# Down product of a two-network layer: Wo high and low as one moving operand of 512 columns, partial sums added outside TensorE

**Trace summary.** The page is one execution under the profiler, slowest core; times in us unless marked ns, Lnnn a source line. Parts: engine busy times, 40 slices in busy tenths (PEclk is TensorE's granted clock), DMA queues, the critical chain, the costliest instruction groups (busy, mean ns, idle before and its releaser), DMA issues.

```text
span 299.7 us, 6629 instructions
## 1 busy us (share of the span) xinstructions
PE 295.5 (99%) x2444; PEld 294.9 (98%) x2444; DVE 213.2 (71%) x401; ACT 171.7 (57%) x278; POOL 21.1 (7%) x38
## 2 busy tenths in 40 slices
PE   8999999999999999999999999999999999999996
PEld 7999999999999999999999999999999999999996
DVE  2799968985578846697378874698646985578635
ACT  3797637862577424964358734586237762576531
POOL 0004220000100001000110001100020000100010
PEclk9999999999999999999999999999999999999999
DMA  5999576732545243550635515364163432210001
GB/s 155 303 360 293 128 227 172 248 130 66 146 125 190 70 137 73 173 185 27 161 84 161 189 26 148 76 205 141 35 172 108 147 133 54 86 37 0 2 1 35
DMA packets 47151, 39.02 MB, mean 130 GB/s; under 512 B 15396, under 2 KB 38820, under 8 KB 47140
## 3 DMA queue, kind: packets, MB, share of 16 engines
q1 hardware_dynamic: 46468, 38.02, 42.4%
q0 software_dynamic: 256, 0.52, 0.9%
q10 hardware_dynamic: 416, 0.33, 0.4%
HBM read 34.93 MB, written 3.93 MB: 130 GB/s over the span
## 4 chain that ended last, share of the span: by engine, by line
PE 97%; DMA 1%; SPq 0%; issue 0%; DVE 0%; DVEq 0%
PE up_lin L729 31%; PE up_gate L729 31%; PE down L739 15%; PE spare L739 8%; PE front L739 8%; PE front L701 4%; DMA T_sb<-in_L_cond_T_dram 1%; PE down L799 1%; DMA steps_sb<-in_itok_B_dram 0%; PE spare L701 0%; SPq L289 0%; SPq L292 0%; PE up_lin L774 0%; DVE out_sb L674 0%; PE spare L790 0%
## 5 line engine op out<-in xcount | busy, mean ns | idle before, releaser
L729 PE MATMUL up_gate<-hT_split,wi_split 128*128 128x256 f32 x768 | 102.7, 283 | 0.0
L729 PE MATMUL up_lin<-hT_split,wi_split 128*128 128x256 f32 x768 | 102.6, 283 | 0.0
L729 PEld LDWEIGHTS up_lin<-hT_split,wi_split 128*128 128x128 f32 x768 | 96.8, 192 | 0.0
L729 PEld LDWEIGHTS up_gate<-hT_split,wi_split 128*128 128x128 f32 x768 | 96.7, 192 | 0.0
L612 DVE TENSOR_TENSOR prod<-up_lin,prod 128x512 f32<-128x512 f32 x64 | 44.2, 690 | 35.2 <-PE up_lin L729 28.0
L483 ACT ACTIVATE prod<-up_gate 128x512 f32<-128x512 f32 x64 | 38.3, 598 | 50.9 <-PE up_gate L729 45.0
L739 PE MATMUL down<-wo_split,prod_split 128*128 128x256 f32 x384 | 47.5, 283 | 0.0
L739 PEld LDWEIGHTS down<-wo_split,prod_split 128*128 128x128 f32 x384 | 46.7, 192 | 0.0
L471 ACT CAST prod_split<-prod 128x512 fp32r<-128x512 f32 x64 | 39.2, 613 | 9.0 <-DVE prod L612 9.0
L597 DVE TENSOR_TENSOR prod_split<-prod,prod_split 128x512 fp32r<-128x512 f32 x64 | 43.7, 682 | 0.7
L583 DVE TENSOR_TENSOR wi_split<-raw,wi_split 128x1024 fp32r<-128x1024 f32 x32 | 38.8, 1212 | 1.3 <-ACT wi_split L460 1.2
(11 more groups left out here) (70 smaller groups left out, 164.8 us busy)
## 6 DMA issues: line engine op xcount, KB each, us to landing
raw<-in_L_cond_Wi_dram SPq DMA_DIRECT2D x32, 512.0 KB, 4.1
raw<-in_L_cond_Wo_dram SPq DMA_DIRECT2D x16, 512.0 KB, 4.1
raw<-in_L_cond_sWi_dram SPq DMA_DIRECT2D x8, 256.0 KB, 6.2
out_dram<-out_sb SPq DMA_DIRECT2D x16, 128.0 KB, 1.7
x_sb<-in_x_dram SPq DMA_DIRECT2D x7, 256.0 KB, 2.8
h_spill<-h_blocks SPq DMA_DIRECT2D x28, 64.0 KB, 1.8
hT_blocks<-h_spill SPq DMA_DIRECT2D x7, 256.0 KB, 2.9
T_blocks<-in_L_cond_T_dram SPq DMA_DIRECT2D x48, 32.0 KB, 2.2
```

The lines of the kernel that those rows point to most:

```text
L729: last = nc.tensor.matmul(bank[:, j, :], wi_split[m][:, net, l, c, f * P:(f + 1) * P], hT_split[:, r, c, :], start=i == 0, stop=i == len(t ...
```

**Old kernel.**

| what | before |
|---|---|
| time, median of 3 runs | 301.88 us |
| profiled execution: its own time / its span | 301.54 us / 299.7 us |
| TensorE matmul busy | 295.5 us (99% of the span) |
| VectorE busy | 213.2 us (71%) |
| ScalarE busy | 171.7 us (57%) |
| chain that ended last | PE 97%, DMA 1% |
| of it the down product (banks down, spare, front) | 15% + 8% + 8% |
| granted TensorE clock, all slices | 9 tenths or more (mean 1.0) |

**Reference program.**

```python
# x: (8, 256, 256); per batch: one T of 100, one expert of 5; D = 256, F = 1024
h = x + einsum('bij,bjk->bik', T[steps - 1], x)
def _gated_ffn(x, wi0, wi1, wo):
    return gelu(x @ wi0, approximate=True) * (x @ wi1) @ wo
share_out  = _gated_ffn(h, sWi0, sWi1, sWo)
expert_out = _gated_ffn(h, Wi0[label], Wi1[label], Wo[label])     # label per batch
gate_in = concatenate([expert_out[:, 0], share_out[:, 0]], axis=-1)
weights = softmax(relu(gate_in @ g0) @ g1, axis=-1)
out = h + expert_out * weights[:, 0] + share_out * weights[:, 1]
```

**Patch.** In a down chunk the product of the high part of the activations with Wo high and with Wo low becomes one matmul of 512 columns into both halves of a bank; the low part of the activations times Wo high goes on into the first half. Each of the four chunks of a batch has a bank for itself. ScalarE copies the second half of the bank to SBUF and VectorE adds it to the first. The expert's chunks of the last batch stay as they were. In the middle and last batches the splits of five of the six weight pieces come one up tile later; TensorE's wait for h (`h_done`) moves from the second shared chunk to the second expert chunk.

```diff
         def down_bank(net, c):
-            return ((down[0], front), (down[1], spare))[net][c][:, 0, :]
+            return ((down[0], spare), (down[1], front))[net][c]
...
-            return {t: [(b + 1, k)] for t, k in ((0, 0), (1, 1), (2, 2), (3, 3), (4, 4), (6, 5))}
+            return {t: [(b + 1, k)] for t, k in ((1, 0), (2, 1), (3, 2), (4, 3), (5, 4), (6, 5))}
...
+        def one_part(kind, net):
+            return kind == "last" and net == EXPERT
...
# gpsimd
-                    pool.wait_ge(row_done, 2 * b + i + 1)
-                    nc.gpsimd.partition_broadcast(gate_half(gate_in, net), gate_half(gate_row[0:1], net), P
+                    pool.wait_ge((shared_summed, expert_summed)[i][0], b + 1)
+                    nc.gpsimd.partition_broadcast(gate_half(gate_in, net), net_sum[0:1, net, 0, :], P
...
# scalar
+            def copy_small(b, net, c):
+                act.wait_ge((down_shared_ready, down_ready)[net][c], b + 1)
+                if c > 0:
+                    act.wait_ge((shared_summed, expert_summed)[net][c - 1], b + 1)
+                else:
+                    wait(act, (shared_summed, expert_summed)[net][SC - 1], b)
+                nc.scalar.copy(net_small[:, net, :], down_bank(net, c)[:, 1, :]
+                               ).then_inc((shared_small, expert_small)[net][c], 1)
...
-                act.wait_ge(down_shared_ready, SC * b + 1)
-                nc.scalar.copy(gate_half(gate_row, SHARED), down_bank(SHARED, 0)[0:1, :]).then_inc(row_done, 1)
-                if kind == "first":
-                    hT_hi(b + 1)
-                act.wait_ge(down_ready[0], b + 1)
-                nc.scalar.copy(gate_half(gate_row, EXPERT), down_bank(EXPERT, 0)[0:1, :]).then_inc(row_done, 1)
+                for net in (SHARED, EXPERT):
+                    if one_part(kind, net):
+                        act.wait_ge(down_ready[0], b + 1)
+                        nc.scalar.copy(net_sum[0:1, net, 0, :], down_bank(net, 0)[0:1, 0, :]).then_inc(expert_summed[0], 1)
+                    else:
+                        copy_small(b, net, 0)
+                    if kind == "first" and net == SHARED:
+                        hT_hi(b + 1)
                 if kind == "middle":
                     hT_hi(b + 1)
                 wait(act, exp_warm_done, b)
                 nc.scalar.activation(act_warm[:, :], ones[:, :], ACT.Exp).then_inc(exp_warm_done, 1)
+                copy_small(b, SHARED, 1)
                 act.wait_ge(shift_done, b + 1)
                 nc.scalar.activation(lexp[:, :], lshift[:, :], ACT.Exp, accum_out=lsum[:, :]).then_inc(exp_done, 1)
+                if not one_part(kind, EXPERT):
+                    copy_small(b, EXPERT, 1)
...
# vector
+            def sum_parts(b, net, c):
+                dve.wait_ge((shared_small, expert_small)[net][c], b + 1)
+                nc.vector.tensor_tensor(net_sum[:, net, c, :], down_bank(net, c)[:, 0, :], net_small[:, net, :], ALU.add
+                                        ).then_inc((shared_summed, expert_summed)[net][c], 1)
...
+                    if not one_part(kind, net):
+                        sum_parts(b, net, 0)
                     dve.wait_ge(gate_in_ready, 2 * b + i + 1)
...
                 nc.vector.tensor_scalar(lshift[:, :], logits[:, :], lmax[:, :], None, ALU.subtract).then_inc(shift_done, 1)
+                sum_parts(b, SHARED, 1)
                 dve.wait_ge(exp_done, b + 1)
...
+                        if c > 0:
+                            sum_parts(b, EXPERT, c)
+                        dve.wait_ge(expert_summed[c], b + 1)
+                        expert = net_sum[:, EXPERT, c, :]
...
# tensor
-                wait(pe, part_done, SC * b - SC)
+                wait(pe, final_done[1], b - 1)
...
             def down_chunk(kind, c, net):
-                terms = [(f, l, r) for f in range(FC) for l, r in PASSES]
-                for i, (f, l, r) in enumerate(terms):
...
-                    last = nc.tensor.matmul(down_bank(net, c), prod_split[:, net, l, f, c * P:(c + 1) * P],
-                                            wo_split[:, net, r, f, :], start=i == 0, stop=i == len(terms) - 1)
+                bank = down_bank(net, c)
+                for f in range(FC):
...
+                    hi, lo = (prod_split[:, net, l, f, c * P:(c + 1) * P] for l in (HI, LO))
+                    if one_part(kind, net):
+                        nc.tensor.matmul(bank[:, 0, :], hi, wo_split[:, net, HI, f, :], start=f == 0, stop=False)
+                        nc.tensor.matmul(bank[:, 0, :], hi, wo_split[:, net, LO, f, :], start=False, stop=False)
+                    else:
+                        nc.tensor.matmul(bank[:, :, :], hi, wo_split[:, net, :, f, :], start=f == 0, stop=False)
+                    last = nc.tensor.matmul(bank[:, 0, :], lo, wo_split[:, net, HI, f, :], start=False,
+                                            stop=f == FC - 1)
                 return last
...
                 down_chunk(kind, 0, EXPERT).then_inc(down_ready[0], 1)
                 if kind != "first":
-                    if kind != "last":
-                        pe.wait_ge(h_done, b + 1)
-                    down_chunk(kind, 1, SHARED).then_inc(down_shared_ready, 1)
+                    down_chunk(kind, 1, SHARED).then_inc(down_shared_ready[1], 1)
+                if kind != "last":
+                    pe.wait_ge(h_done, b + 1)
                 down_chunk(kind, 1, EXPERT).then_inc(down_ready[1], 1)
```

More of the change, by code:

```diff
@@ L92, in conditioned_residual_kernel @@
         g0T_sb = sb("g0T_sb", [P, DC, 2 * D])
-        gate_row = sb("gate_row", [1, 2 * D])
         gate_in = sb("gate_in", [P, 2 * D])
@@ L107, in conditioned_residual_kernel @@
         wgt = sb("wgt", [P, 2])
-        part = sb("part", [P, SC, D])
+        net_sum = sb("net_sum", [P, 2, SC, D])
+        net_small = sb("net_small", [P, 2, D])
+        part = net_sum[:, SHARED]
         out_sb = sb("out_sb", [P, SC, D])
@@ L147, in conditioned_residual_kernel @@
         hT_ready, hT_hi_done, hT_lo_done = sem("hT_ready"), sem("hT_hi_done"), sem("hT_lo_done")
+        down_shared_ready = [sem(f"down_shared{c}_ready") for c in range(SC)]
         gate_ready, lin_ready = sem("gate_ready"), sem("lin_ready")
+        shared_small = [sem(f"shared{c}_small") for c in range(SC)]
+        expert_small = [sem(f"expert{c}_small") for c in range(SC)]
+        shared_summed = [sem(f"shared{c}_summed") for c in range(SC)]
+        expert_summed = [sem(f"expert{c}_summed") for c in range(SC)]
         gelu_done, prod_done = sem("gelu_done"), sem("prod_done")
@@ L157, in conditioned_residual_kernel @@
             ("hT_lo_done", hT_lo_done))}
-        down_shared_ready, z_added = sem("down_shared_ready"), sem("z_added")
-        row_done, gate_in_ready = sem("row_done"), sem("gate_in_ready")
+        z_added = sem("z_added")
+        gate_in_ready = sem("gate_in_ready")
         z_done, z_relu_done, l_part_done = sem("z_done"), sem("z_relu_done"), sem("l_part_done")
@@ L665, in batch @@
                 for c in range(SC):
-                    dve.wait_ge(down_shared_ready, SC * (b + 1))
-                    nc.vector.scalar_tensor_tensor(out=part[:, c, :], in0=down_bank(SHARED, c), scalar=wgt[:, 1:2],
+                    dve.wait_ge(shared_summed[c], b + 1)
+                    nc.vector.scalar_tensor_tensor(out=part[:, c, :], in0=net_sum[:, SHARED, c, :], scalar=wgt[:, 1:2],
                                                    in1=h_keep[:, c, :], op0=ALU.mult, op1=ALU.add
@@ L670, in batch @@
                 for c in range(SC):
+                    if one_part(kind, EXPERT):
+                        dve.wait_ge(down_ready[c], b + 1)
+                        expert = down_bank(EXPERT, c)[:, 0, :]
+                    else:
[3 more added lines that the diff above has]
+                        expert = net_sum[:, EXPERT, c, :]
                     dve.wait_ge(part_done, SC * b + c + 1)
-                    dve.wait_ge(down_ready[c], b + 1)
                     wait(dve, out_stored[c], 16 * b)
-                    nc.vector.scalar_tensor_tensor(out=out_sb[:, c, :], in0=down_bank(EXPERT, c), scalar=wgt[:, 0:1],
+                    nc.vector.scalar_tensor_tensor(out=out_sb[:, c, :], in0=expert, scalar=wgt[:, 0:1],
                                                    in1=part[:, c, :], op0=ALU.mult, op1=ALU.add
@@ L733, in down_chunk @@
             def down_chunk(kind, c, net):
-                terms = [(f, l, r) for f in range(FC) for l, r in PASSES]
-                for i, (f, l, r) in enumerate(terms):
-                    if kind == "first" and c == 0 and i % (len(terms) // 2) == 0:
+                bank = down_bank(net, c)
+                for f in range(FC):
+                    if kind == "first" and c == 0 and f % FPH == 0:
                         pe.wait_ge(piece_split[WO[f // FPH]], 2 if net == EXPERT else 1)
-                    last = nc.tensor.matmul(down_bank(net, c), prod_split[:, net, l, f, c * P:(c + 1) * P],
```

(15 more changed lines are left out.)

**After the run.** The kernel needs nearly the same time, 0.45% less.

The changed kernel takes 300.35 us (median of six runs, 300.04 to 301.08) against 301.85 us for the kernel before: 1.50 us less, ratio 0.9955 with a 95% interval of 0.9945 to 0.9965. The forecast was 298.9 us, 3.0 us less. The profiled execution took 300.32 us, its span is 298.4 us.

A forecast was written before the change was run, and what follows sets the result against it. TensorE was taken to set the end nearly everywhere, busy 295.5 of 299.7 us. From 301.9 us, 3.2 saved on matmuls and 0.2 added for the tail gave 298.9 us, range 296.4 to 300.2.

The forecast's parts named there:

- 240 x 13.3 ns = 3.2 us: Down product on TensorE: 240 merged pairs each save a fixed 13.3 ns per matmul, 3.2 us in all, on the path.
- the 13.3 ns might be the weight load showing through: Down matmuls: 512 columns would hide the weight load whole, saving 240 x 26.7 = 6.4 us, about 295.7 us; no separate chance.
- the columns alone might set the price: Down matmuls: 512 columns cost 240 ns, saving nothing; longer tail and brief TensorE hold give 302.6 us; slower side's chance 0.08.
- copies and sums stay off the path: ScalarE copy 0.36 us, VectorE sum about 0.48; about 1.5 us remain before TensorE's next batch, so it should not wait.
- the longer tail costs 0.2 us: Last batch, VectorE: second shared chunk's sum between shift and reciprocal delays the final output by 0.1 to 0.2 us.
- the pieces one tile later are still ahead of their use: Weight pieces one tile later still come before they are needed; no time was given to this in the sum.

**Why the prediction had the direction right and the size wrong.**

**Main cause of the measured outcome.** The change turns two matmuls of 256 columns into one of 512 in 240 places, and each place saves 6.7 ns: a pair of 512 and 256 takes 353.3 ns where three matmuls took 360. 240 x 6.7 ns = 1.6 us, and the kernel went from 301.85 to 300.35 us. With the wide matmul alone taken apart again, and banks, copies, sums and the later weight pieces kept, the kernel took 301.67 us against 301.68 before, so the gain is the wide matmul's and the rest comes to nothing on balance.

**The step that failed: the term 240 x 13.3 ns = 3.2 us, from a price of 226.7 ns for a 512-column matmul in this stream.** The prediction took 13.3 ns a matmul as a fixed cost beside the columns, and so saved 13.3 ns a place. The runs gave 6.7 ns a place, 1.6 us. In chains of 32 matmuls of one width, appended behind the kernel, the price holds: 119.7, 173.4 and 226.6 ns for 256, 384 and 512 columns, at a granted clock of 1.00, the 2.4 GHz level. But it does not add up in the stream that the change makes, where 512 and 256 come in turn; there a pair takes 353.3 ns and not 346.7, a surplus of 6.7 ns, and half of the forecast gain is paid back. Put in order of eight wide and eight narrow matmuls, the same work took 299.50 us, a chunk 2.80 us instead of 2.83 (2.77 without any surplus). The surplus even hangs on what ran before: the same pairs, appended behind the kernel, ran at 346.7 ns behind eight matmuls of 384 columns and at 353.3 behind 256 or 512. In the kernel the down product comes behind up tiles of 256 columns. With Wo high and low in one stretch of memory the kernel took 300.34 us, as with two; and in appended chains of pairs, all behind 256 columns, the output's form, the low weights, the second reading of the same rows of Wo and the other engines' work were each taken out, and the pair still took 353.3 ns. What inside TensorE makes the surplus stays open.

The Trainium skill, "TensorE: Matmul & The Clock Gate", section "Back-to-back issue gap", says that in a stream of weight load and matmul pairs the spacing is set by both together, while a matmul by itself follows at N / 2.4 + 2.5 ns. This trace fits that as far as it goes: with weights loaded for each, 256 columns take 120.0 ns, not the formula's 109.2, and 512 take 226.6, not 215.8; no run here leaves the loads out, so what part of the 13.3 ns is theirs is not shown. For 512 columns in such a stream the section gives about 131 ns; here the 226.6 ns measured decide.

**That the 13.3 ns might be the weight load showing through, which 512 columns would hide whole (295.7 us).** Refuted: in the chain of 512 columns alone each matmul still carries 13.3 ns beside its columns, so the wide matmul does not lose them.

**That the columns alone might set the price, so that 512 cost 240 and nothing is saved (302.6 us with a longer tail).** Not so: 226.6 ns in a chain of one width, and the pair in the kernel is cheaper than 360 ns.

**That copies and sums stay off the path.** Right: the copy took 0.38 us and the sum 0.42 us, the low half of the turned h stood 1.65 us ahead of TensorE's need (1.5 forecast), and TensorE shows no idle time in the down product.

**That the longer tail costs 0.2 us.** Wrong, and small; it came to nothing: the sum falls into the time in which VectorE waited for ScalarE's exponential anyway (the reciprocal starts 0.36 us after the shift's end, before and after), and the final output follows the start of the last matmul by 0.32 us, 0.37 before.

**That the pieces one tile later are still ahead of their use, and have no part in the sum.** They are ahead of their use, but the shift has a worth of its own, which the sum put at nothing: it takes a split of 1.22 us on VectorE out of the way right after the first batch's output, which ends at 50.8 us with the sums and at 49.7 without them. With the pieces put back the kernel took 301.01 us, and TensorE waited 0.36 us for the bank of its third up tile in the second batch and came 0.6 us later to the product that gives the next h. Without this part of the change some 0.6 us of the gain would be lost. That leaving it out of the sum did no harm is luck: it offsets a cost of the sums, VectorE's later end of a batch, that was left out too.

**What to carry to other kernels.**

A price per matmul read from a chain of one width holds for that stream; before it is summed over a stream that mixes widths, look at the pitch of the mixed pair itself, since a surplus of 6.7 ns on 347 halved the gain here. Where widths must be mixed, try runs of one width: here they cost less than strict turns (299.50 against 300.35 us), at no change of the work. And where work is added behind one stage, ask which job of the next stage on that engine stands between it and the bank that TensorE wants: moving the weight splits one tile later, one of which (1.22 us) stood in the way, was worth 0.6 us beside a gain of 1.5.

**What was not expected of the hardware.**

- A chain of 512 and 256 columns in turn has two paces, 346.7 and 353.3 ns a pair, and kept the one it took up to its end, 12 or 16 pairs; eight matmuls of 384 columns ahead gave the faster one, 256 or 512 the slower, at a granted clock of 1.00 for both. Why is open.
- A moving operand in one, two or four stretches of memory costs the same: 7.25 us for 32 matmuls of 512 columns each way (7.28 in the first of these chains, which holds the turn from 256).
